# Layer 1 of the early chunks by pairs of patch rows: three products for two outputs, and a two-engine evacuation

**Trace summary.** How to read it: one execution, slowest core, us unless ns; L and a number is a source line. 1 busy time by engine, 2 the same in 40 slices (tenths; PEclk the granted TensorE clock), 3 DMA queues, 4 the chain that set the end, 5 groups by cost and what they waited for, 6 DMA issues and landing times.

```text
span 423.4 us, 6047 instructions; the slowest of 8 cores (420.3 to 423.4 us)
## 1 busy us (share of the span) xinstructions
PE 398.7 (94%) x2332; PEld 256.4 (61%) x2332; DVE 225.4 (53%) x460; ACT 196.3 (46%) x240; POOL 55.6 (13%) x178
## 2 busy tenths in 40 slices
PE   4999999999929999999977989999999999999996
PEld 1895758776615645565544645565556677865665
DVE  2085895828796989898467444754322311111110
ACT  2342946878505577987566534453222311111123
POOL 1220411201000064112320001000100000000001
PEclk9787999999977999999998999999999999999999
DMA  8999999999919997279872000998899983222232
GB/s 205 301 325 321 322 315 330 329 324 327 309 50 252 156 173 150 52 156 212 187 185 94 0 2 0 292 186 181 183 207 207 209 264 135 94 106 119 91 117 99
DMA packets 15804, 80.15 MB, mean 189 GB/s; under 512 B 1952, under 2 KB 4384, under 8 KB 15008
## 3 DMA queue, kind: packets, MB, share of 16 engines
q1 hardware_dynamic: 15776, 79.77, 69.5%
HBM read 61.94 MB, written 34.59 MB: 228 GB/s over the span
## 4 chain that ended last, share of the span: by engine, by line
PE 73%; DMA 10%; DVE 9%; ACT 3%; issue 3%; SPq 0%; POOL 0%; POOLq 0%; ACTq 0%; DVEq 0%
PE psum L1013 68%; DMA big<-xs 6%; DVE bn L762 3%; DMA big<-xu 3%; PE psum L1164 2%; PE psum L1075 2%; DMA store<-xl 2%; PE psum L1134 1%; DVE big L902 1%; ACT junk L621 1%; DVE store L922 1%; DVE store L902 1%; ACT store L665 0%; ACT big L665 0%; ACT store L634 0%
## 5 line engine op out<-in xcount | busy, mean ns | idle before, releaser
L1013 PE MATMUL psum<-store,wparts 128*128 128x384 f16 (+36 forms) x1512 | 217.3, 304 | 4.7 <-DVE store L922 2.4
L1013 PEld LDWEIGHTS psum<-store,wparts 128*128 128x128 f16 x1512 | 136.7, 97 | 82.6 <-issue 7.0
L1013 PE MATMUL psum<-store,bands 128*128 128x384 f32 (+23 forms) x384 | 118.8, 459 | 5.0 <-POOL store L555 5.0
L1013 PEld LDWEIGHTS psum<-store,bands 128*128 128x128 f32 x384 | 72.5, 202 | 38.4 <-issue 14.0
L762 DVE BATCH_NORM_STATS2 bn<-store 128x6 f32<-128x512 f32 (+4 forms) x88 | 43.7, 564 | 18.3 <-POOL store L555 18.1
L709 ACT ACTIVATE big<-psum,sc 128x512 f32<-128x512 f32 (+13 forms) x21 | 17.4, 828 | 76.7 <-PE psum L1013 75.9
L983 DVE TENSOR_SCALAR big<-psum,sc 128x896 f32<-128x896 f32 (+11 forms) x16 | 15.4, 960 | 61.4 <-PE psum L1013 61.4
L634 ACT ACTIVATE store<-store,sc 128x128 f32<-128x128 f32 (+15 forms) x32 | 36.8, 1193 | 10.9 <-DMA store<-xl 10.9
L762 DVE BATCH_NORM_STATS2 bn<-big 128x6 f32<-128x512 f32 (+1 forms) x48 | 29.5, 680 | 22.6 <-DMA big<-xu 22.5
L613 ACT ACTIVATE store<-psum 128x128 f32<-128x128 f32 (+10 forms) x22 | 17.5, 802 | 40.7 <-PE psum L1013 33.5
L1013 PE MATMUL psum<-big,wparts 128*128 128x504 f16 (+5 forms) x162 | 33.3, 351 | 1.3 <-DVE store L902 1.3
(11 more groups left out here) (189 smaller groups left out, 271.9 us busy)
## 6 DMA issues: line engine op xcount, KB each, us to landing
big<-xu SPq DMA_DIRECT2D x16, 1023.5 KB, 23.0
out_u<-xu SPq DMA_DIRECT2D x16, 1023.5 KB, 17.4
store<-xl SPq DMA_DIRECT2D x2, 1032.0 KB, 12.4
store<-xl SPq DMA_DIRECT2D x2, 968.0 KB, 25.5
store<-xl SPq DMA_DIRECT2D x2, 904.0 KB, 26.8
out_l<-big SPq DMA_DIRECT2D x2, 896.0 KB, 13.8
store<-xl SPq DMA_DIRECT2D x2, 840.0 KB, 28.8
store<-xl SPq DMA_DIRECT2D x2, 776.0 KB, 29.3
```

Source lines behind the costliest of these rows:

```text
L1013: ins = T.matmul(out[:, t:t + cnt, o:o + width], wt, src[:, :, p0:p0 + width], start=b not in seen, stop=last_of[b] == n)
```

**Old kernel.**

| | before |
|---|---|
| profiled execution, its time | 425.2 us |
| its span, slowest core (core 0) | 423.4 us |
| all cores | 420.3 to 423.4 us |
| busy share PE / DVE / ACT / POOL | 94% / 53% / 46% / 13% |
| chain of waits, PE's share | 73% |
| stage 340 to 400 us: PE busy | 60.0 of 60 us |
| the same stage: DVE / ACT busy | 10.1 / 9.6 us |
| the same stage: granted TensorE clock, DMA share | 1.00; 0.23 to 0.45 |

**Task.**

```python
xm = where(tril, gn(x), 0)                       # 8 groups over 16 channels, eps 1e-5
y  = conv(xm, w[:, None], padding=((5, 0), (5, 5)), groups=16)
x  = x + where(tril, y, 0)                       # layer 0, then the same again with L1 weights
```

**Patch.** For a pair of patch rows a (even) and b (odd), with weights W0 (own row) and W1 (row above), the outputs W0·a + W1·b' and W0·b + W1·a (b' is the odd row of the pair above) are formed from three products: u = (W0+W1)·a, v = W1·(b'-a), w = W0·(b-a). Then even = u + v and odd = u + w. The differences are formed by VectorE in fp32 before they are split, in place for b-a and in a spare buffer for b'-a; W0+W1 is formed by GpSimd. Each product has half the columns and a PSUM bank of its own; chunks 5 to 7 are run in two parts of four tiles. ScalarE writes u (scaled, with the bias) to the even rows of the output buffer; VectorE then adds w into the odd rows and v into the even rows. Outputs of these chunks are stored with even and odd rows apart. Splitting starts after step 3 instead of step 0, and the steps of q 0 and 1 come before those of q 2, 3 and 4.

```diff
-STEPS1 = [(ch, q) for ch in range(CPG) for q in range(FE)] + [(ch, q) for q in range(FE, NQ) for ch in range(CPG)]
+STEPS1 = [(ch, q) for pair in ((0, 1), (2,), (3,), (4,)) for ch in range(CPG) for q in pair] + [(ch, q) for q in range(FE, NQ) for ch in range(CPG)]
+SPLIT_SLOT0 = 3
 def splits_after(s):
-    return range(min(NE, 2 * s), min(NE, 2 * s + 2))
+    return range(min(NE, max(0, 2 * (s - SPLIT_SLOT0))), min(NE, max(0, 2 * (s - SPLIT_SLOT0) + 2)))
+def tiles_of(s):
+    q = STEPS1[s][1]
+    n = TPC if q < FE or TPC * nc_of(q) // 2 <= BANK else TPC // 2
+    return [(t, t + n) for t in range(0, TPC, n)]
+PARTS1 = [(s, t0, t1) for s in range(NS1) for t0, t1 in tiles_of(s)]
...
     if u[0] == "step1":
-        return banks(STEPS1[u[1]][1])
+        q = STEPS1[PARTS1[u[1]][0]][1]
+        return banks(q) if q < FE else 3
...
# GpSimd
+            for ch in range(CPG):
+                G.tensor_tensor(wparts[:, 0, ch, :, 0], wparts[:, 1, ch, :, 0], wparts[:, 1, ch, :, 1], ALU.add).then_inc(s_wsum, 1)
# ScalarE
-                A.activation(tiled(out_stage(s))[:, 0:n], ps1(s)[:, 0:n], ACT.Identity, scale=KS1[ch], bias=OB[ch]).then_inc(s_out_a, 1)
+                    src, out = ps1_pairs(n)[0], paired_out(s)[:, t0:t1, 0]
+                A.activation(out, src, ACT.Identity, scale=KS1[ch], bias=OB[ch]).then_inc(s_out_a, 1)
...
                 for k in splits_after(s):
+                    act.wait_ge(s_diff, k + 1)
...
-                    A.activation(parts(*SPLITS[k])[0][:, :, PAD:], raw_of(*SPLITS[k]), ACT.Identity, scale=SZ).then_inc(s_fhi, 1)
+                    A.activation(af_of(*SPLITS[k])[:, 0], paired(raw_of(*SPLITS[k])), ACT.Identity, scale=SZ).then_inc(s_fhi, 1)
+                    act.wait_ge(s_mm1, parts_upto(e_free_after(*SPLITS[k])))
+                    A.activation(e_of(*SPLITS[k])[:, 0], e_stage(k), ACT.Identity, scale=SZ).then_inc(s_fhi, 1)
# VectorE
+            def differences(k):
+                v, e = raw_of(*SPLITS[k]), e_stage(k)
+                if k >= 2:
+                    dve.wait_ge(s_flo, k - 1)
+                V.tensor_tensor(e[:, :, 1:], odds(v)[:, :, :-1], evens(v)[:, :, 1:], ALU.subtract)
+                link(V.tensor_scalar(e[:, :, 0:1], evens(v)[:, :, 0:1], -1.0, None, ALU.mult))
+                V.tensor_tensor(odds(v), odds(v), evens(v), ALU.subtract).then_inc(s_diff, 1)
...
+                    dve.wait_ge(s_mm1, n + 1)
+                    dve.wait_ge(s_out_a, n + 1)
+                    _, even, odd = ps1_pairs(n)
+                    out = paired_out(s)[:, t0:t1]
+                    link(V.scalar_tensor_tensor(out[:, :, 1], odd, KS1[ch], out[:, :, 0], ALU.mult, ALU.add))
+                    V.scalar_tensor_tensor(out[:, :, 0], even, KS1[ch], out[:, :, 0], ALU.mult, ALU.add).then_inc(s_out_v, 1)
...
-                    V.scalar_tensor_tensor(lo[:, :, PAD:], raw_of(*SPLITS[k]), SZ, hi[:, :, PAD:], ALU.mult, ALU.subtract).then_inc(s_flo, 1)
+                    for r, v in enumerate((evens(raw_of(*SPLITS[k])), odds(raw_of(*SPLITS[k])))):
+                        V.scalar_tensor_tensor(af[:, 1, :, r], v, SZ, af[:, 0, :, r], ALU.mult, ALU.subtract)
+                    dve.wait_ge(s_fhi, 2 * k + 2)
+                    V.scalar_tensor_tensor(e[:, 1], e_stage(k), SZ, e[:, 0], ALU.mult, ALU.subtract).then_inc(s_flo, 1)
+                for k in splits_after(s + 1):
+                    differences(k)
# TensorE
+            def pairs(n):
...
+                for dj in (1, 0):
+                    for r, x in ((0, own[:, :, :, 0]), (1, e), (2, own[:, :, :, 1])):
...
+                        for wpart, xparts in ((0, (0, 1)), (1, (0,))):
+                            wt = (wparts[:, 0, ch, wpart, 0, dj], wparts[:, 1, ch, wpart, 1, dj], wparts[:, 1, ch, wpart, 0, dj])[r]
+                            plan += [(r, t, cnt, wt, src[:, xpart], k0) for t, cnt, src, k0 in moves for xpart in xparts]
+                if q == FE and t0 == 0:
+                    for r, di in ((1, 0), (1, 1), (2, 0), (2, 1)):
...
+                                plan.append((r, 0, 1, wparts[:, 1, ch, wpart, di, 0], src, 0))
```

More of the change, by code:

```diff
@@ L169, with parts_upto, e_free_after @@
 AHEAD = 2
+SPLIT_SLOT0 = 3
 def splits_after(s):
-    return range(min(NE, 2 * s), min(NE, 2 * s + 2))
+    return range(min(NE, max(0, 2 * (s - SPLIT_SLOT0))), min(NE, max(0, 2 * (s - SPLIT_SLOT0) + 2)))
[4 more added lines that the diff above has]
+PARTS1 = [(s, t0, t1) for s in range(NS1) for t0, t1 in tiles_of(s)]
+def parts_upto(s):
+    return sum(p[0] <= s for p in PARTS1)
+E_AT, _at = {}, {"big": 0, 0: 0, 1: 0}
+for _q in range(FE, NQ):
+    _home = "big" if _q < 8 else 0 if _q < 13 else 1
+    E_AT[_q] = _home, _at[_home]
+    _at[_home] += TPC * nc_of(_q) // 2
+assert all(n <= BIG_WORDS if home == "big" else n <= CHUNK_AT[home + 1] - CHUNK_AT[home] for home, n in _at.items())
+def e_free_after(ch, q):
+    home = E_AT[q][0]
+    return STEPS1.index((ch, 1 if home == "big" else home + 2))
 def prep_for(step):
@@ L193 @@
          + [("early", k) for k in range(NE - STATS_BEFORE, NE)] + [("step0", s) for s in range(NS0)]
-         + [("step1", s) for s in range(NS1)])
+         + [("step1", n) for n in range(len(PARTS1))])
 def unit_banks(u):
@@ L210, in psum_places @@
         n = unit_banks(u)
-        p = -(-p // n) * n % PSUM_BANKS
+        p = -(-p // n) * n % PSUM_BANKS if n != 3 else p if p + n <= PSUM_BANKS else 0
         at[u] = p
@@ L215, in psum_places @@
             used[b] = UNITS.index(u)
-        p += n
+        p = (p + n) % PSUM_BANKS
     return at, after
@@ L347, in parts, with af_of, e_of, e_stage @@
             return hi_lo(tile_m1[ch][:, :], 1) if q < 0 else hi_lo(hi_lo_at(ch, q), TPC)
+        def af_of(ch, q):
+            v = store[ch][:, CHUNK_AT[q - 1]:CHUNK_AT[q - 1] + TPC * nc_of(q)]
+            return v.bitcast(F16).rearrange("p (h t two k) -> p h t two k", h=2, t=TPC, two=2)
+        def e_of(ch, q):
+            home, at = E_AT[q]
+            words = TPC * nc_of(q) // 2
+            v = big[ch][:, at:at + words] if home == "big" else store[ch][:, CHUNK_AT[home] + at:CHUNK_AT[home] + at + words]
+            return v.bitcast(F16).rearrange("p (h t k) -> p h t k", h=2, t=TPC)
+        def e_stage(k):
+            v = (junk[:, :].bitcast(F32), bands[:, 0].rearrange("p c d j m -> p (c d j m)"))[k % 2]
+            return tiled(v[:, 0:TPC * nc_of(SPLITS[k][1]) // 2])
+        def evens(v):
+            return v.rearrange("p t (k two) -> p t k two", two=2)[:, :, :, 0]
+        def odds(v):
+            return v.rearrange("p t (k two) -> p t k two", two=2)[:, :, :, 1]
+        def paired(v):
+            return v.rearrange("p t (k two) -> p t two k", two=2)
         def pads(ch, q):
@@ L375, in out_at, with paired_out @@
             return (edges_flat, 0) if s % NOUT == 0 else (big_all, (CPG + s % NOUT - 1) * BIG_WORDS)
+        def paired_out(s):
+            return out_stage(s).rearrange("p (t two k) -> p t two k", t=TPC, two=2)
         def out_stage(s):
@@ L397, in ps0, with ps1, ps1_pairs @@
             return bank_view(("step0", s), STEPS0[s][1])
-        def ps1(s):
-            return bank_view(("step1", s), STEPS1[s][1])
+        def ps1(n):
+            return bank_view(("step1", n), STEPS1[PARTS1[n][0]][1])
+        def ps1_pairs(n):
+            s, t0, t1 = PARTS1[n]
+            at, half = PSUM_AT["step1", n] * BANK, nc_of(STEPS1[s][1]) // 2
+            return [psum[:, at + BANK * r:at + BANK * r + (t1 - t0) * half].rearrange("p (t k) -> p t k", k=half) for r in range(3)]
         def diagonal_ps(s):
@@ L461, in conv_kernel @@
         s_formed = sem("early_chunk_formed")
-        s_fpad = sem("early_pads_zeroed")
+        s_diff = sem("early_differences_done")
+        s_wsum = sem("layer1_weights_summed")
         s_fhi = sem("early_hi_done")
@@ L580, in _ @@
                     G.tensor_tensor(strip, strip, mask_x1[:, :, 0:w], ALU.mult).then_inc(s_formed, 1)
+            pool.wait_ge(s_mm, NS0)
+            pool.wait_ge(s_w, 4 * CPG)
+            for ch in range(CPG):
+                G.tensor_tensor(wparts[:, 0, ch, :, 0], wparts[:, 1, ch, :, 0], wparts[:, 1, ch, :, 1], ALU.add).then_inc(s_wsum, 1)
             pool.wait_ge(s_fix1, 1)
             for s, (ch, q) in enumerate(STEPS1):
-                pool.wait_ge(s_out_a, s + 1)
-                pool.wait_ge(s_out_v, splits_upto(s))
+                pool.wait_ge(s_out_a, parts_upto(s))
+                pool.wait_ge(s_out_v, outs_v_upto(parts_upto(s) - 1))
                 f = out_stage(s)
@@ L590, in _ @@
                     link(G.tensor_scalar(f[:, 4:NI], f[:, 4:NI], fix1[:, ch, 9:10], None, ALU.add))
[L591 to L599, removed]
+                if q < FE:
+                    v = diagonal(*out_at(s), q, first, last)
+                    G.tensor_tensor(v, v, fix1[:, ch, 0:4].unsqueeze(1).broadcast_to([P, last - first, 4]), ALU.add).then_inc(s_fixed, 1)
+                    continue
+                for odd in range(2):
```

(110 more changed lines are left out.)

**Predicted.** The prediction took TensorE to bound the changed stage and summed 424.0 - 18 (fewer columns) + 2 (VectorE stalls) + 1 (few parts in flight) + 1.3 (longer end) = 410.3 us; it predicted 410.5 us, range 406.5 to 417.

**Effect.** The kernel now needs 2.2% less time.

The changed kernel takes 414.42 us (median of 4 runs, 413.75 to 415.23); the kernel before, its four runs taken together, 423.8 us. The ratio is 0.9777, 95% interval 0.9757 to 0.9797: faster by 9.4 us.

The account below looks back on a forecast made before the run.

Parts of the forecast that it names:

- TensorE's work in the early chunks: Early stage, 22 steps: a quarter of the columns removed, 12 full-width products becoming 9, so 67 us instead of 85.0, 18 less.
- estimate of 36 ns for the smallest matmuls: Steps at q 15: 16-column matmuls cost about 36 ns, so the new step of 27 matmuls takes about 0.97 us.
- nearly full: VectorE, step 3 to 13: about 54 us of differences and splits, some 18 us of evacuation, against about 70 of TensorE.
- 2 us of stalls: Around steps 9 to 12: a charge of 2 us because VectorE is nearly full.
- the few parts in flight at the end: After q 14 and 15: two parts in flight, evacuation chain about 1.4 us, longer than a step, costing 1 us.
- stores overlap: Stores of outputs: claimed to overlap with other work; no time was charged for them.
- The end after the last ScalarE evacuation: Kernel's end: two further VectorE operations and another GpSimd one in the last evacuation add 1.3 us.
- The rival of the forecast: Eleven splitting steps: VectorE and ScalarE starve TensorE by 2 us each, about 430 us; slower by over 0.3% given 0.06.

**Why the prediction was nearly right, and where it was off.**

The main cause of the outcome is that TensorE, which bounded the early stage before, has a quarter fewer columns to stream there: its own work fell from 85.0 to 66.9 us. Issuing one of the three products twice, which restores the old column count in shorter matmuls and leaves the new splits and evacuation as they are, brought it back to 88.0 us and the kernel to 428.66 us (one run), above the 422.25 us of the kernel before on that chip.

Term by term, the forecast was 410.3 us and the measurement 414.42:

- TensorE's work in the early chunks was forecast at 67 us, 18 less. Measured 66.9. The estimate of 36 ns for the smallest matmuls, from the shortest steps of the old kernel, was good enough for this: the last step, 27 matmuls forecast at 0.97 us, took 0.86.
- VectorE was said to be nearly full, since differences and splits read 2.5 times the elements they read before, and 2 us of stalls were charged for it. This is the term that was mis-sized. On core 0 TensorE waited 2.29 and 1.57 us for VectorE, 3.9 in all, and on 7 of 8 cores about 1.5 us more went to half clock behind the first wait. The engine was right: with only the splits spread from two after a step to one after a step, from the ninth step on, the stage fell from 74.0 to 70.5 us on core 0 (on another chip), the half-clock stretch went and the kernel took 409.64 us. But the sum of VectorE's work against TensorE's over eleven steps was the wrong way to size it, and the sum was itself too low. It put differences and splits at 54 us; six operations for each of 22 chunks at the cost that it had read come to 66 us, and the trace has 66.8. With 18 us of evacuation that is 85 us against the 70 of TensorE, so the sum done right would have forecast a starved TensorE. That a charge of 2 us came as near to the 5.4 us as it did was in part luck. The work did not have to fit in those 70 us: it began at 271.0 us, before the first of these steps had ended, and ran on to 358.1, behind the last. VectorE had no backlog at the start of the stage; what counted was a lump of 4.5 us of other work, queued ahead of an evacuation that TensorE needed within one part of 2 to 3 us.
- One us was charged for the few parts in flight at the end: three PSUM banks a part leave two parts in flight, and their evacuation goes through ScalarE and then VectorE twice. Measured: gaps of 0.24, 0.50 and 0.98 us on core 0, 1.7 in all. A part of the last one is ScalarE's wait for an output buffer's store, which was left out ("stores overlap"). With the splits spread and space of its own for those outputs the last gap was still 0.77 us, so the evacuation is the larger share.
- The end after the last ScalarE evacuation was forecast 1.3 us longer: measured 4.4 against 3.15 us. The two VectorE operations run to 403.98 (0.69 us past ScalarE's end), and GpSimd then mends even and odd rows apart, by four operations instead of two, 1.08 us instead of 0.52:

```profile
403.38 0.28 DVE L1093 SCALAR_TENSOR_TENSOR big<-psum,sc,big 128x64 f32<-128x64 f32 x1 [0.80 <-ACT big L798]
...
403.70 0.28 DVE L1094 SCALAR_TENSOR_TENSOR big<-psum,sc,big 128x64 f32<-128x64 f32 x1
...
404.13 0.19 POOL L677 TENSOR_TENSOR big<-big,fix 128x1 f32<-128x1 f32 x1 [0.36 <-DVE big L1094]
404.40 0.23 POOL L680 TENSOR_TENSOR big<-big,fix 128x14 f32<-128x14 f32 x1
404.71 0.19 POOL L677 TENSOR_TENSOR big<-big,fix 128x1 f32<-128x1 f32 x1
404.98 0.23 POOL L680 TENSOR_TENSOR big<-big,fix 128x14 f32<-128x14 f32 x1
```

With the measured terms the sum is 424.0 - 18.1 + 3.9 + 1.5 + 1.7 + 1.25 = 414.3 us, against 414.4 measured. That this closes to 0.1 us is luck in part: the terms are those of core 0, whose span was 407.3 us, while on the slowest core a store made the early stage 1 us longer (75.0 us) and the late part began 1.4 us earlier than before. The rival of the forecast, a starved TensorE at 430 us, had the right engines, but hit one step of eleven by 2.3 us and one by 1.6, not all by 2. During the late steps VectorE's lumps made it up to 2.4 us late for an evacuation (ScalarE took its half of one late part at 305.34, VectorE the other at 307.73), but a late part lasts 7.6 to 9.5 us and its successor had banks of its own, so TensorE did not wait.

```profile
305.34 1.04 ACT L798 ACTIVATE edges<-psum,sc 128x832 f32<-128x832 f32 x1 [3.33 <-PE psum L1130]
307.73 1.14 DVE L1087 TENSOR_SCALAR edges<-psum,sc 128x832 f32<-128x832 f32 x1
```

What stays open: the stretch at half clock came after the first gap on seven cores (2.28 to 2.29 us on six, 3.27 on one) and not on the eighth (2.30 us), and nothing run here sets its cause apart. How often a store holds an output buffer, as on the slowest core of the profiled execution (3.11 us at 340.42, TensorE's gap 3.27 instead of 2.29 us), and why on some cores only, was not tried either.

**What to carry to other kernels.**

Where an engine that works in order both prepares later data and empties the buffers of the engine that bounds the kernel, compare the largest lump of preparation that can stand ahead of an evacuation with the slack of one buffer, and not only total work with total time. Here lumps of 3 to 4.5 us cost 5.4 us of the stage, and spreading them gave 3.5 us back; in the late steps ahead of it, where a part lasts about 8 us, lumps of up to 8.5 us (281.91 to 290.44) cost nothing. A product scheme that saves a quarter of the matmul columns must pay for its recombination: here 18 us of TensorE's time bought 9.4 us. For the last, smallest tiles, price the longer chain of evacuation and store by itself, since no later work hides it.

**What the runs showed of the hardware.**

A gap of 2.28 to 2.29 us in TensorE's work on six cores, and of 3.27 us on a seventh, was followed by some 3 us at a granted clock of about 0.5, that is 1.2 GHz instead of 2.4; on core 3, with a gap of 2.30 us at the same place, the clock stayed at 1.00. In the early stage of the other kernels a gap of 2.41 us was followed by such a stretch, and gaps of 2.15 and 1.68 us were not, nor was that of 1.57 us in this one. Earlier in the execution the two outcomes overlap more widely: half clock came after a gap of 1.98 us (in the run with one product issued twice, core 5 at 222.98), and none after one of 2.82 us (in the run with the splits spread, core 3 at 223.92). So the length of the gap alone does not decide it. The Trainium skill, page "TensorE: Matmul & The Clock Gate", section "Part 1: The HAM clock gate", says that activity decides between two rates and that the moment of the change varies from run to run. The trace agrees with the first: the clock fell from 1.00 to 0.50 around an idle stretch. Of the second it shows that the cores of one execution differ: the first three matmuls of 352 columns took 0.61 us on core 3 and 1.04 us on core 6. A gap near 2.3 us thus cost either about 2.3 or about 3.8 us here, the larger on six of the seven cores that had one.
